# W's transpose and the bias in one transfer behind the first strip's fifth block

**Trace summary.** One profiled execution on the slowest core, in us unless ns is written; L12 is line 12 of the kernel. 1 busy time (PEld: TensorE's weight loads), 2 busy tenths in 40 slices (PEclk: granted clock), 3 DMA queues, 4 the chain that ended last, 5 costly groups with the idle time before them and its releaser, 6 DMA issues.

```text
span 962.6 us, 15728 instructions
## 1 busy us (share of the span) xinstructions
PE 883.1 (92%) x6308; PEld 821.0 (85%) x6308; DVE 534.9 (56%) x562; ACT 556.3 (58%) x983; POOL 119.7 (12%) x172
## 2 busy tenths in 40 slices
PE   0277799899899999999999999999999999999998
PEld 0177799799899999999999998989988888888886
DVE  5262251051151444165332146999988888888886
ACT  2834423325434353728866557854488778778886
POOL 4010200010000101013222013312100000000000
PEclk9999999999899999999999999999999999999999
DMA  9999999999999999999999999899999999999920
GB/s 338 415 422 420 420 420 411 412 412 412 420 399 422 419 415 420 421 420 419 420 419 416 413 419 418 347 425 361 350 418 400 398 390 386 387 389 386 384 116 33
DMA packets 54007, 373.39 MB, mean 388 GB/s; under 512 B 6112, under 2 KB 6496, under 8 KB 9520
## 3 DMA queue, kind: packets, MB, share of 16 engines
q1 hardware_dynamic: 52704, 368.40, 94.2%
q0 software_dynamic: 1232, 4.00, 1.2%
HBM read 368.18 MB, written 4.19 MB: 387 GB/s over the span
## 4 chain that ended last, share of the span: by engine, by line
PE 68%; DMA 26%; ACT 2%; issue 2%; SPq 1%; DVE 0%; DVEq 0%
PE main_ps L922 34%; DMA block_sb<-adj 13%; PE main_ps L951 11%; PE main_ps L959 11%; PE main_ps L953 11%; DMA guest_sb<-rows_adj 6%; DMA block_sb<-rows_adj 5%; DMA guest_sb<-adj 2%; ACT block_sb L1035 1%; PE z_ps L900 1%; ACT guest_sb L1035 1%; PE turn_ps L973 1%; PE main_ps L932 1%; SPq L734 1%; SPq L731 1%
## 5 line engine op out<-in xcount | busy, mean ns | idle before, releaser
L922 PE MATMUL main_ps<-z_sb,block_sb 128*128 128x129 f32 (+1 forms) x3712 | 432.6, 277 | 20.5 <-DMA block_sb<-adj 19.4
L922 PEld LDWEIGHTS main_ps<-z_sb,block_sb 128*128 128x128 f32 x3712 | 424.8, 193 | 24.9 <-DMA block_sb<-adj 24.4
L1035 ACT ACTIVATE block_sb<-block_sb 128x2048 f32<-128x2048 f32 (+3 forms) x101 | 146.2, 1448 | 185.0 <-DMA block_sb<-rows_adj 184.8
L816 DVE TENSOR_TENSOR low_sb<-block_sb,high_sb 128x1024 fp32r<-128x1024 f32 x174 | 205.9, 1228 | 24.5 <-ACT high_sb L1067 24.0
L788 DVE TENSOR_TENSOR total_sb<-total_sb,main_ps 128x516 f32<-128x516 f32 (+1 forms) x98 | 67.5, 689 | 243.1 <-PE main_ps L922 243.0
L1067 ACT ACTIVATE high_sb<-block_sb 128x1024 fp32r<-128x1024 f32 x174 | 173.9, 1050 | 47.2 <-issue 38.0
L951 PE MATMUL main_ps<-high_sb,zhi_sb 128*128 128x512 f32 x456 | 180.1, 395 | 0.0
L953 PE MATMUL main_ps<-high_sb,zlo_sb 128*128 128x512 f32 x456 | 178.0, 390 | 0.0
L959 PE MATMUL main_ps<-low_sb,zhi_sb 128*128 128x512 f32 x456 | 122.5, 390 | 0.0
L922 PE MATMUL main_ps<-z_sb,guest_sb 128*128 128x129 f32 (+1 forms) x832 | 103.1, 285 | 15.7 <-issue 11.0
L922 PEld LDWEIGHTS main_ps<-z_sb,guest_sb 128*128 128x128 f32 x832 | 100.5, 201 | 16.7 <-issue 11.2
(11 more groups left out here) (61 smaller groups left out, 454.4 us busy)
## 6 DMA issues: line engine op xcount, KB each, us to landing
block_sb<-adj SPq DMA_DIRECT2D x203, 1024.0 KB, 8.9
block_sb<-rows_adj SPq DMA_DIRECT2D x74, 1024.0 KB, 10.2
guest_sb<-adj SPq DMA_DIRECT2D x53, 1024.0 KB, 8.3
guest_sb<-rows_adj SPq DMA_DIRECT2D x17, 1024.0 KB, 9.2
x_sb<-x SPq DMA_DIRECT2D x16, 256.0 KB, 10.2
out<-y_sb POOLq DMA_DIRECT2D x15, 256.0 KB, 6.8
out<-y_sb SPq DMA_DIRECT2D x2, 128.0 KB, 1.7
wT_sb<-wT SPq DMA_DIRECT2D x1, 64.0 KB, 2.6
```

The costliest lines, as they stand in the source:

```text
L816: nc.vector.tensor_tensor(low_sb[slot_of[n]][:, 2 * h:2 * h + 2], slot_ap(slot_of[n])[:, 2 * h:2 * h + 2], high_sb[(2 * k + h) % HALVES][: ...
L922: mm = nc.tensor.matmul(stat_tile(pair, c, width), tile[:, a, c * P:(c + 1) * P], z_sb[:, j, a, 0:width], start=first and a == 0 and c % 2 ...
L1035: nc.scalar.activation(piece, piece, ACT.Copy, accum_out=pieces_sb[:, s % 2, a, which:which + 1]).then_inc(pieces_done, 1)
```

**Old kernel.**

| | before |
|---|---|
| time, median of 3 (lowest to highest) | 962.32 us (960.8 to 963.93) |
| the profiled execution: its time, its span | 964.35 us, 962.6 us |
| TensorE busy, share of the span | 883.1 us, 92% |
| VectorE, ScalarE, GpSimd busy | 534.9, 556.3, 119.7 us |
| bytes moved, mean rate | 373.39 MB, 388 GB/s |
| chain that ended last: PE, DMA, ACT | 68%, 26%, 2% |
| 12 to 36 us: PE busy, rate of the transfers | 2.79 us, 423 GB/s |
| 64 to 250 us: PE busy, rate | 167.87 of 186 us, 416 GB/s |
| 450 to 640 us: PE busy, rate | 185.62 of 190 us, 409 GB/s |
| 640 to 900 us: PE busy, rate | 260.00 of 260 us, 387 GB/s |

**Task.**

```python
def _L0_gnn_ref(X, A, W, b):
    A_hat = A + jnp.eye(n, dtype=A.dtype)
    d_inv_sqrt = A_hat.sum(axis=1) ** (-0.5)
    A_norm = d_inv_sqrt[:, None] * A_hat * d_inv_sqrt[None, :]
    H = A_norm @ X
    return H @ W.T + b
h = jnp.maximum(_layernorm(x, axis=-1), 0.0)
x = x + _L0_gnn_ref(h, adj, L0_gnn_W, L0_gnn_b)
```

**Change tried.** W's transpose and 128 equal rows of the bias are laid side by side on the host, as an array of 128 rows of 256 numbers (1 KB a row). One transfer brings it into one tile, and SyncE issues it ahead of the sixth load of a block, the fifth being the one before. The two earlier transfers and their semaphores are gone; the waits of TensorE and GpSimd are on the new one.

```diff
+CONSTANTS_AT = 5
...
-        wT_sb = sb("wT_sb", [P, D])
-        bias_sb = sb("bias_sb", [P, D])
+        constants_sb = sb("constants_sb", [P, 2 * D])
...
                     sp.dma_start(x_sb[:, i % 2].rearrange("p a d -> p (a d)"), x_v[i]).then_inc(x_loaded[i], 16)
-                    if i == 0:
-                        sp.dma_start(wT_sb[:], wT).then_inc(weights_loaded, 16)
                     continue
                 n = n - sum(load[0] == "x" for load in plan.sequence[:n])
+                if n == CONSTANTS_AT:
+                    sp.dma_start(constants_sb[:], constants).then_inc(constants_loaded, 16)
...
-            pe.wait_ge(weights_loaded, 16)
+            pe.wait_ge(constants_loaded, 16)
...
-            pool.dma_start(bias_sb[:], b[0:1, :].to_broadcast([P, D])).then_inc(bias_loaded, 16)
...
-                    pool.wait_ge(bias_loaded, 16)
+                    pool.wait_ge(constants_loaded, 16)
...
+        "constants": np.concatenate([np.asarray(L0_gnn_W).T, np.tile(np.asarray(L0_gnn_b).reshape(1, D), (P, 1))], axis=1),
```

More of the change, by code:

```diff
@@ L477, in run, with preln_gcn_kernel @@
         self.end = max(done.values())
-def preln_gcn_kernel(nc, x, adj, rows_adj, wT, b, out):
+def preln_gcn_kernel(nc, x, adj, rows_adj, constants, out):
     F32, F32R = mybir.dt.float32, mybir.dt.float32r
@@ L599, in preln_gcn_kernel @@
         x_loaded = [sem(f"x_loaded{s}") for s in range(NS)]
-        weights_loaded = sem("weights_loaded")
-        bias_loaded = sem("bias_loaded")
+        constants_loaded = sem("constants_loaded")
         ident_zeroed = sem("ident_zeroed")
@@ L899, in project @@
                 for a in range(TILES):
-                    mm = nc.tensor.matmul(z_ps[:, a], hand_sb[:, a * P:(a + 1) * P], wT_sb[:], start=True, stop=True)
+                    mm = nc.tensor.matmul(z_ps[:, a], hand_sb[:, a * P:(a + 1) * P], constants_sb[:, 0:D], start=True, stop=True)
                 mm.then_inc(projected, 1)
@@ L1169, in add_bias @@
                 if s == 0:
-                    pool.wait_ge(bias_loaded, 16)
-                nc.gpsimd.tensor_tensor(x_sb[:, s % 2], x_sb[:, s % 2], bias_sb[:, None, :].to_broadcast([P, TILES, D]),
+                    pool.wait_ge(constants_loaded, 16)
+                nc.gpsimd.tensor_tensor(x_sb[:, s % 2], x_sb[:, s % 2], constants_sb[:, None, D:2 * D].to_broadcast([P, TILES, D]),
                                         ALU.add).then_inc(x_biased, 1)
@@ L1231 @@
         "rows_adj": np.stack(pieces),
-        "wT": np.ascontiguousarray(np.asarray(L0_gnn_W).T),
-        "b": np.ascontiguousarray(L0_gnn_b).reshape(1, D),
+        "constants": np.concatenate([np.asarray(L0_gnn_W).T, np.tile(np.asarray(L0_gnn_b).reshape(1, D), (P, 1))], axis=1),
     }
```

**Estimate beforehand.** Transfers were taken to bound the kernel where the change acts, with a slow early stream. About 1.3 us from the bias plus 0.4 us from W, less 0.3 us for the new transfer, gave 1.4 us: 960.9 us, range 958.9 to 963.0.

**Outcome.** Change in run time: -0.31%.

The kernel after takes 959.65 us (median of 12 runs, 959.4 to 961.78) against 962.45 us before (12 runs, 960.8 to 966.08). The ratio is 0.9969, with a 95% interval of 0.9956 to 0.9982: 0.31% faster, about 2.8 us, and the interval reaches from 1.7 to 4.2 us.

A forecast was written before the change was run, and what follows sets the result against it.

The forecast's parts named there:

- the old bias transfer blocked the stream of blocks: Slow stream from 1.6 to 8.0 us: bias's queue took 1.6 us of all engines; about 1.3 us expected back.
- W at the front costs its issue, 0.4 us: At the start of SyncE's queue, W's issue holds the blocks back by 0.42 us; 0.4 us counted as gain.
- The sum: Over the whole kernel: about 1.3 us from the bias, 0.4 us from W, less 0.3 us: 1.4 us earlier.
- The new transfer's own price: In the full stream behind five blocks, the new transfer adds 128 KB, 0.3 us by the stream's rate.
- The way to a slower end: Slow start belongs to the stream itself; new rows cost 1.6 us, less 0.4: 963.5 us; slower by over 0.3%: 0.06.
- That the head start reaches the end nearly whole: From first microseconds to end: 1.4 us carries through, transfers and TensorE alternating until 640 us, then TensorE busy without gap.
- That the later arrival costs nothing: Constants land near 17 us; GpSimd's add (16.60 us) has slack until near 31 us, TensorE starts at 30.33 us.
- The chance of 0.80 for a change within 0.3%: On the whole kernel's time: 0.80 for within 0.3%, 0.14 for faster and 0.06 for slower by over 0.3%.

**Why the prediction was right in direction and half the size.**

It said 960.9 us, 1.4 us less than the 962.32 us of its three runs of before, within 958.9 to 963.0 us; 959.65 us was measured, 2.8 us less than the 962.45 us of twelve runs of before. Two terms of its sum stood for gains.

**The main cause: the old bias transfer blocked the stream of blocks, right.** The prediction read from the software queue's share that the bias's 64 KB took 1.6 us of all 16 transfer engines, and expected 1.3 us back. With W alone moved and the bias left as it was, the stream was 1.56 us behind the kernel after by the time 20 MB of blocks had been started, and the trace of that kernel shows no packet of a block starting between 6.09 and 7.28 us while the bias's packets last up to 2.12 us. What it did not know was the reason. With the bias read from 128 equal rows on the same queue at the same place its packets fell from 1970 to 159 ns in the median, so it was the repeated reading of one row. Why that is slow stays open.

**W at the front costs its issue, 0.4 us: the step that missed, by the measure of the stream.** The prediction counted 0.42 us of SyncE's queue and no more. With the bias alone moved and W left ahead of the blocks, the stream was 0.94 us behind the kernel after at 20 MB. With ScalarE issuing W at the start, so that SyncE went from x straight to the blocks, it came to 51.22 us, against 51.32 us of the kernel after: the whole of it came back, with W's bytes still at the front. So it is W's place in SyncE's queue, and it costs the stream more than the issue's own length. The records show where the gap opens: with W ahead the first packet of a block starts at 3.15 us, in the kernel after at 2.53 us, and 1 MB of blocks have been started at 6.47 and 5.39 us. In between the blocks' own packets are slow: 24 of those started by 12 us last over 0.5 us, against 12 in the kernel after and 2 with ScalarE issuing W, where 0.31 us is the median. Whether the late issue or W's packets ahead in the same queue makes them so was not separated.

**The sum.** The two parts, 1.56 and 0.94 us, already hold the later transfer of the bytes; together they are 2.5 us at 20 MB, in the interval of the measured gain, 1.7 to 4.2 us, where the prediction had 1.4. The new transfer's own price, 0.3 us, was about right: its 128 packets of 1 KB took 46 ns each, 0.37 us of 16 engines. But the sum charged it without a credit for the same 128 KB that were gone from the front. The packets of the bias and W took 1.61 and 0.22 us of 16 engines before, so 1.46 us were saved in transfers, where the sum had 1.3 less 0.3. The way to a slower end, that the new packets would cost as much as the bias's in the full stream, is excluded by the 46 ns.

**What the times leave open.** The times of the single changes don't add up as the stream does at 20 MB: with the bias alone moved the ratio was 0.9973, with W alone 0.9976, with both 0.9969. Either change alone brought most of the gain, and their intervals of some 0.1% either way overlap. So the shares rest on the traces, one profile each, and the kernel before itself varied by 0.95 us at 20 MB between two profiles. The end is set later than at 20 MB: in these profiles the spans differ from that of the kernel after as the streams do at 250 MB, within 0.2 us, while the lags shrink or grow by up to 2.2 us between 20 and 250 MB. With the bias left at its old place the lag of 1.56 us was 0.94 us at 250 MB and 1.0 us in the span; with W left at its old place 0.94 us became 0.29 us, and 0.5 us in the span. So the bias is the larger part at both points, but the 2.5 us are not shown to reach the end as a sum, and at the end W's cost is not told apart from the 0.4 us that was forecast.

**That the head start reaches the end nearly whole: right for the whole change.** TensorE's first product came 3.32 us sooner, the last strip's scaling 4.4 us, the end 4.4 us, in the first pair of profiles. Against the second profile of before, the first product was 2.26 us sooner (52.54 to 50.28 us) and the end 1.9 us (a span of 960.1 to 958.2 us). The two straddle the 2.8 us of the medians. It is not shown for a lead of a microsecond or less, as the lags changed by as much on the way. TensorE's granted clock, in the mean 0.991 before and 0.995 after, is not the cause: the kernel with W issued by ScalarE had 0.991 and a span of 958.1 us.

**That the later arrival costs nothing: right.** The constants landed at 16.5 us; GpSimd's add began at 17.82 us and TensorE at 25.88 us.

The chance of 0.80 for a change within 0.3% was a consequence of the undersized sum: the measured 0.31% lies just beyond that line, where 0.14 had been put, and its interval, 0.18 to 0.44%, leaves open on which side.

**What to carry to other kernels.**

Where transfers bound a kernel from its first microsecond, look at the rate in slices of half a microsecond until it reaches its plateau, and ask of each hole which small transfer is in flight: here a transfer of 64 KB brought a stream of over 400 GB/s down to 10 and then 0 in slices of 0.4 us. Don't spread one short row of memory over 128 partitions by a transfer while the stream runs; lay it out as equal rows, or join it to another array. Put the first large transfers first in the queue that issues them, and give small ones to an engine that is idle at the start, or to a place behind a few large ones: this brought the stream forward, though its own share of the time was too small to be told by these runs. Follow a head start to a later point too, as it can shrink or grow on the way.

**What was not expected of the hardware.**

- A transfer that reads one row of 512 bytes 128 times has packets of 4096 bytes that last 1.97 us in the median (1.79 and 1.67 us in two other profiles); from 128 equal rows they last 0.16 us. From SyncE's queue, where it has packets of 512 bytes that last 0.14 us at most, the same reading brought the whole stream down to 55 to 136 GB/s for nearly 3 us.
- One small transfer, issued in 0.42 us on SyncE's queue ahead of the first blocks, cost about 1 us of stream at 20 MB (0.94 us against the kernel after, 1.04 us against W issued by ScalarE). By 250 MB the first of these lags was 0.29 us.
- The start of the unchanged kernel is not the same in every execution: two profiles differ by 0.95 us at 20 MB and by 1.13 us in the landing that the first strip waits for.
